# A quantized feed-forward kernel: weight transposes moved from TensorE to DMA, and the last turn of the first matmul run by token quarter

## What was changed

The weight tiles of turns 1 to 7 are transposed by a DMA from SBUF to SBUF that SyncE issues (`dma_start_transpose`, 128 x 1024 elements of 2 bytes, 28 tiles of `w1` and 32 of `w2`), straight to their final place, instead of by TensorE and a VectorE copy. The rows of `w2` are prepared earlier by one turn, two in the first turn. The last turn takes its 16 groups in another order, so that the first token quarters end first; the sums `TF1` to `TF4` are formed between its group maxima, the first three parts of block 0 are loaded early in it, and the other five (four of them into buffers of their own, `HF0`) after the eighth group. GpSimd scales half of block 0's parts, and the sums of block 0 are formed in another order.

```diff
+        HF0 = [words(X[5] + i * 1024, 1024).rearrange("p (i s) -> p i s", i=4) for i in range(4)]
-        W2B = [words(X[6] + 1024 + i * 512, 512).bitcast(BF16) for i in range(2)]
+        W2B = [words(X[6] + 1024 + i * 512, 512).bitcast(F16) for i in range(2)]
...
+        LAST_ORDER = ((0, 0), (1, 0), (0, 1), (1, 1), (2, 0), (3, 0), (2, 1), (3, 1),
+                      (0, 2), (1, 2), (2, 2), (3, 2), (0, 3), (1, 3), (2, 3), (3, 3))
...
+                def transpose_w1(m, slot, par):
+
+                    sp.wait_ge(w1_b, m + 1)
+                    ge(sp, mm1, RAMP_GELU + NG * (m - 3))
+                    sp.sem_inc(sp_steps, 1)
+                    sp.dma_start_transpose(W1S[slot], W1B[par]).then_inc(w1_tr[par], 16)
+
+                def transpose_w2(u, r, k):
+                    sp.wait_ge(w2_b, u + 1)
+                    sp.sem_inc(sp_steps, 1)
+                    sp.dma_start_transpose(W2T[:, 8 * k:8 * k + 8, bass.ds(r * P, P)], W2B[k % 2]
+                                           ).then_inc(w2_tr[k % 2], 16)
...
+                def turn_dma(q, jj):
+                    first = isinstance(q, int)
                     j = G0 * q + jj
+                    load_w1(j + 3, (jj + 3) % 2)
                     for tg in range(NG):
+                        store_h(j, tg, NG * (j - G0) + tg, tg)
+                        if tg == 0:
+                            transpose_w1(G0 * (q - 1) + jj + 2, (jj + 2) % G0, jj % 2)
+                        if first and tg in (1, 2):
+                            u = 2 * jj + tg - 1
+                            transpose_w2(u, u // 4, u % 4)
+                        if not first and tg == 1:
+                            transpose_w2(G0 * q + jj, q, jj)
+                        if first and tg == 2 and jj == 1:
+                            load_w2(1)
+                        if tg == 2 and jj == 3:
+                            load_w2(q + 1)
...
+                load_w1(NI - 1, 1)
+                for n, (jj, tg) in enumerate(LAST_ORDER):
+                    store_h(G0 * LAST_Q + jj, tg, NG * (NI - 2 * G0) + n, n % 4)
+                    if n == 0:
+                        transpose_w1(NI - G0 - 2, 2, 0)
+                    if n == 1:
+                        for s in h_st:
+                            sp.wait_ge(s, H_ST_LAST)
+                        for q8 in range(3):
+                            load_h_part(0, q8)
+                    if n == 2:
+                        transpose_w1(NI - G0 - 1, 3, 1)
...
+                    if 3 <= n < 7:
+                        transpose_w2(25 + n, 7, n - 3)
+                    if n == 7:
+                        for s in w2_tr:
+                            sp.wait_ge(s, 16 * 2 * NC)
+                        load_h_part(0, 3)
+                        sp.wait_ge(w2_b, 4 * NC)
+                        for q8 in range(4, 7):
+                            load_h_part(0, q8)
+                        for s in h_st[0:2]:
+                            sp.wait_ge(s, H_ST_LAST + 2 * 16)
+                        load_h_part(0, 7)
...
+                pool.wait_ge(h_coef, 1)
+                for q8 in (1, 3, 5, 7):
+                    pool.wait_ge(*h_part_ld(0, q8))
+                    nc.gpsimd.tensor_scalar(h_part(0, q8), h_part(0, q8), ish, MAGIC, ALU.mult, ALU.add
+                                            ).then_inc(hn0_pool, 1)
...
-                scale_h(0, range(8))
+                scale_h(0, (0, 2, 4, 6))
...
+                for n in range(NG * G0):
+                    if n < 2:
+                        prep_w1(NI - G0 - 2 + n, n, 2 + n, (NI - G0) // 2)
+                    if n == 15:
+                        w2_form(TF4, B21, TF2, 3)
+                    group_max(NG * (NI - 2 * G0) + n, n % 4)
+                    if n == 1:
+                        prep_w2(NC - 1)
...
+                    if n == 6:
+                        for s_ in w2_tr:
+                            dve.wait_ge(s_, 16 * 2 * NC)
+                    if n in (6, 7):
+                        w2_form(TF1, B12, B11, 2 * n - 12)
+                        w2_form(TF1, B12, B11, 2 * n - 11)
...
-                def w2_transpose(u, slot):
-                    pe.wait_ge(w2_b, u + 1)
-                    ge(pe, w2_ready, u - 1)
-                    transposes(lambda c: bank_t(4 + slot)[:, c, :], lambda c: W2B[slot][:, c * P:(c + 1) * P], NC,
-                               identb[:, :]).then_inc(w2_T, 1)
...
+                def group_product(q, jj, tg_, g, slot):
+                    pe.wait_ge(w1_tr[jj % 2], 16 * (2 * (q - 1) + jj // 2 + 1))
                     pe.wait_ge(gelu, RAMP_GELU + g - 1)
```

More of the change, by code:

```diff
@@ L215, in flamingo_wkv_ffn @@
         w1_ld = [sem(f"w1_ld{i}") for i in range(2)]
-        w1_inv, w1_b, w1_T = sem("w1_inv"), sem("w1_b"), sem("w1_T")
+        w1_inv, w1_b = sem("w1_inv"), sem("w1_b")
+        w1_tr = [sem(f"w1_tr{i}") for i in range(2)]
+        w2_tr = [sem(f"w2_tr{i}") for i in range(2)]
         w2_ld = sem("w2_ld")
-        w2_inv, w2_b, w2_T, w2_ready = (sem(n) for n in ("w2_inv", "w2_b", "w2_T", "w2_ready"))
+        w2_inv, w2_b = (sem(n) for n in ("w2_inv", "w2_b"))
         sw2_st, srow_ld, brow_ld = sem("sw2_st"), sem("srow_ld"), sem("brow_ld")
@@ L222, in flamingo_wkv_ffn @@
         hf_ld = [sem(f"hf_ld{i}") for i in range(4)]
-        hn_ready, hq_ready, mm2 = (sem(n) for n in ("hn_ready", "hq_ready", "mm2"))
+        hf0_ld = [sem(f"hf0_ld{i}") for i in range(4)]
+        hn_ready, hn0_pool, hq_ready, mm2 = (sem(n) for n in ("hn_ready", "hn0_pool", "hq_ready", "mm2"))
         hs_ready, w2f_ready = sem("hs_ready"), sem("w2f_ready")
@@ L240, in flamingo_wkv_ffn, with h_part, h_part_ld @@
         H_ORDER = (0, 4, 1, 5, 2, 6, 3, 7)
+        LAST_Q = NQ - 1
+        LAST_ORDER = ((0, 0), (1, 0), (0, 1), (1, 1), (2, 0), (3, 0), (2, 1), (3, 1),
+                      (0, 2), (1, 2), (2, 2), (3, 2), (0, 3), (1, 3), (2, 3), (3, 3))
+        H_ST_ALL = 2 * 16 * G0 + 16 * (NI - G0)
+        H_ST_LAST = 2 * 16 * G0 + 16 * G0 * (LAST_Q - 1)
+        def h_part(B, q8):
+            return HF0[q8 - 4] if isinstance(B, int) and B == 0 and q8 >= 4 else HF[q8 % 4]
+        def h_part_ld(B, q8):
+            if isinstance(B, int) and B == 0:
+                return (hf0_ld if q8 >= 4 else hf_ld)[q8 % 4], 16
+            return hf_ld[q8 % 4], 16 * (2 * B + q8 // 4)
         with nc.Block() as block:
@@ L312, in _, with load_w1, load_w2 @@
                 sp.dma_start(W2F, w2[0:P, :]).then_inc(w2_ld, 16)
+                transpose_w1(0, 0, 0)
                 store_ramp(7, 3)
-                def turn_dma(q, jj, last):
+                transpose_w1(1, 1, 1)
+                def load_w1(j, slot):
+                    sp.wait_ge(w1_b, j - G0 - 1)
+                    sp.dma_start(W1F[slot], w1[bass.ds(j * P, P), :]).then_inc(w1_ld[slot], 16)
+                def load_w2(r):
+                    sp.wait_ge(w2_b, 4 * r)
+                    sp.dma_start(W2F, w2[bass.ds(r * P, P), :]).then_inc(w2_ld, 16)
@@ L317, in turn_dma, with store_h @@
+                def store_h(j, tg, g, slot):
+                    sp.wait_ge(gelu, RAMP_GELU + g + 1)
+                    sp.dma_start(h_dram[4 * tg:4 * tg + 4, :, bass.ds(j, 1), :].rearrange("t p o s -> p t (o s)"),
+                                 HST[slot].rearrange("p (t s) -> p t s", t=4)).then_inc(h_st[slot], 16)
+                def turn_dma(q, jj):
+                    first = isinstance(q, int)
                     j = G0 * q + jj
[L318 to L321, removed]
+                    load_w1(j + 3, (jj + 3) % 2)
@@ L347, in _ @@
+                for jj in range(G0):
+                    turn_dma(1, jj)
+                with sp.Fori(2, NQ - 1) as q:
                     for jj in range(G0):
-                        turn_dma(q, jj, False)
+                        turn_dma(q, jj)
                 sp.wait_ge(h_st[3], 2 * 16 * G0)
@@ L353, in _ @@
                              ).then_inc(brow_ld, 16)
[L354 to L358, removed]
-                for s in h_st:
[L360 to L366, removed]
+                load_w1(NI - 1, 1)
[10 more added lines that the diff above has]
+                        transpose_w1(NI - G0 - 1, 3, 1)
+                        sp.wait_ge(w2_inv, NC)
+                        sp.dma_start(sw2_dram.rearrange("c p -> p c"), sw2[:, :],
+                                     allow_slow_non_contiguous=True).then_inc(sw2_st, 16)
+                    if 3 <= n < 7:
[10 more added lines that the diff above has]
+                        load_h_part(0, 7)
+                    if n == 9:
+                        sp.wait_ge(sw2_st, 16)
+                        sp.dma_start(SROW, sw2_dram.rearrange("(a c) p -> a (c p)", a=1).to_broadcast([P, D])
+                                     ).then_inc(srow_ld, 16)
+                for s in h_st:
+                    sp.wait_ge(s, H_ST_ALL)
                 sp.wait_ge(x2_st, 16 * 7)
@@ L371, in load_h @@
                 def load_h(B, q8):
```

(159 more changed lines are left out.)

63 lines of the change are left out of this document (22 added, 41 removed).

## What the kernel has to compute

```python
def _dyn_quant_linear(x, w, b):
    qx, sx = _quant_per_tensor(x)        # scale = max|x| / 127, over the whole tensor
    qw, sw = _quant_per_channel(w)       # scale = max|w| / 127, per row of w
    acc = jnp.matmul(qx.astype(jnp.int32), qw.T.astype(jnp.int32))
    return acc.astype(jnp.float32) * (sx * sw) + b

x = x + jnp.tanh(g_xattn[0]) * wkv(time_decay, time_first, layernorm(x), ctx)
h = gelu(_dyn_quant_linear(layernorm(x), w1, b1))
x = x + jnp.tanh(g_ffn[0]) * _dyn_quant_linear(h, w2, b2)
```

## Baseline

| | |
|---|---|
| median of 3 runs | 1328.16 us (1327.08 to 1328.95) |
| profiled execution, its own time | 1329.19 us |
| its span | 1327.1 us |
| PE (TensorE matmul) busy | 1084.8 us, 82% |
| DVE (VectorE) busy | 1015.5 us, 77% |
| ACT (ScalarE) busy | 627.9 us, 47% |
| POOL (GpSimd) busy | 394.4 us, 30% |
| DMA queue q1, share of 16 engines | 54.8% |

### Profiler output for the unedited kernel

One profiled execution on the slowest core, in us unless ns is written; L12 is line 12 of the kernel. 1 busy time (PEld: TensorE's weight loads), 2 busy tenths in 40 slices (PEclk: granted clock), 3 DMA queues, 4 the chain that ended last, 5 costly groups with the idle time before them and its releaser, 6 DMA issues.

```text
span 1327.1 us, 18096 instructions
## 1 busy us (share of the span) xinstructions
PE 1084.8 (82%) x5326; PEld 570.2 (43%) x5377; DVE 1015.5 (77%) x1318; ACT 627.9 (47%) x755; POOL 394.4 (30%) x352
## 2 busy tenths in 40 slices
PE   2655555555359799999999999975699999999998
PEld 1443444444235444444444444431244444444443
DVE  5999999999978655655656565647888788788883
ACT  3576677766569533333323333224354454453540
POOL 3554454545400122233223322321022131131221
PEclk9955555555569899999999999986799999999999
DMA  6333434243013465665657566839377677776862
GB/s 254 122 115 144 190 126 168 86 189 127 1 64 127 143 230 195 223 223 190 237 178 242 179 232 197 283 113 237 135 288 245 252 287 245 257 269 239 287 217 95
DMA packets 119920, 253.16 MB, mean 191 GB/s; under 512 B 7968, under 2 KB 73552, under 8 KB 118864
## 3 DMA queue, kind: packets, MB, share of 16 engines
q1 hardware_dynamic: 119888, 252.76, 54.8%
HBM read 152.07 MB, written 100.67 MB: 190 GB/s over the span
## 4 chain that ended last, share of the span: by engine, by line
PE 55%; DVE 22%; issue 9%; DMA 7%; POOL 3%; ACT 2%; DVEq 1%; SPq 0%; POOLq 0%; ACTq 0%
PE psum L1342 24%; PE psum L1311 20%; DVE arena L782 9%; DMA arena<-in_L_ffn_w_dram 5%; PE psum L1274 4%; PE psum L1355 4%; PE psum L1213 3%; DVE am L1011 2%; DVE mx L860 2%; DMA arena<-h_spill 2%; DVE bns L805 2%; DVE arena L787 1%; POOL arena L439 1%; DVE arena L1067 1%; POOL arena L441 1%
## 5 line engine op out<-in xcount | busy, mean ns | idle before, releaser
L1311 PE MATMUL psum<-arena 128*128 128x512 bf16 x1750 | 389.0, 380 | 2.2
L1342 PE MATMUL psum<-arena 128*128 128x512 f16 x1536 | 338.3, 382 | 11.8 <-ACT arena L747 10.3
L1213 PE MATMUL psum<-identf,arena 128*128 128x128 f32 x769 | 194.5, 425 | 171.8 <-DVE arena L787 80.4
L718 ACT ACTIVATE arena<-psum,cols,sc 128x1024 f32<-128x1024 f32 x112 | 135.0, 1205 | 296.8 <-PE psum L1311 294.5
L1311 PEld LDWEIGHTS psum<-arena 128*128 128x128 bf16 x1792 | 174.7, 98 | 206.3 <-issue 2.5
L1213 PEld LDWEIGHTS psum<-identf,arena 128*128 128x128 f32 x769 | 144.6, 219 | 221.3 <-DVE arena L787 99.2
L1342 PEld LDWEIGHTS psum<-arena 128*128 128x128 f16 x1536 | 151.0, 98 | 197.0 <-ACT arena L747 10.8
L1030 DVE TENSOR_REDUCE hmax<-arena 128x1024 f32 (+1 forms) x112 | 135.5, 1216 | 129.5 <-ACT arena L718 129.3
L730 ACT ACTIVATE arena<-arena,one 128x1024 f32<-128x1024 f32 x128 | 156.6, 1238 | 101.7 <-DMA arena<-h_spill 98.7
L546 POOL TENSOR_TENSOR arena<-arena 128x1024 f32<-128x1024 f32 x32 | 85.6, 2687 | 320.4 <-DMA arena<-x_spill 320.4
L782 DVE TENSOR_TENSOR_SCAN arena<-dec,psum 128x512 f32<-128x512 f32 x128 | 148.5, 1202 | 0.0
(11 more groups left out here) (115 smaller groups left out, 1008.6 us busy)
## 6 DMA issues: line engine op xcount, KB each, us to landing
arena<-h_spill SPq DMA_DIRECT2D x128, 512.0 KB, 4.6
h_spill<-arena SPq DMA_DIRECT2D x112, 512.0 KB, 2.9
arena<-in_ctx_dram SPq DMA_DIRECT2D x16, 1024.0 KB, 11.8
x_spill<-arena SPq DMA_DIRECT2D x8, 2048.0 KB, 6.6
arena<-in_L_ffn_w_dram SPq DMA_DIRECT2D x32, 512.0 KB, 4.3
arena<-in_L_ffn_w_dram SPq DMA_DIRECT2D x8, 2048.0 KB, 9.1
arena<-x_spill SPq DMA_DIRECT2D x32, 512.0 KB, 5.5
out_dram<-arena SPq DMA_DIRECT2D x32, 512.0 KB, 2.7
```

What stands on the lines that cost most here:

```text
L718: nc.scalar.activation(HST[tg].rearrange("p (a s) -> p a s", a=2), psum[:, 2 * (tg % 2):2 * (tg % 2) + 2, :], ACT.Gelu, scale=sc1[:, G0 + ...
L1213: last = nc.tensor.transpose(dst(i), src(i), ident)
L1311: last = nc.tensor.matmul(bank(2 * (tg_ % 2) + h), W1S[jj][:, c, :], xqT(2 * tg_ + h)[:, c, :], start=(c == 0), stop=(c == NC - 1))
L1342: last = nc.tensor.matmul(bank(k), lhs[:, i, :], rhs[:, i, :], start=(i == 0 and not onto), stop=(i == KH - 1), skip_group_check=onto)
```

## Forecast, written ahead of the run

The prediction took TensorE to bound the first matmul, 55.4 us of matmul in a 59 us turn. 1328 - 30 (transposes) - 24 (passage) = 1274 us, plus 3 us for waits: 1277 us, range 1256 to 1318 us.

## On the chip

Change in run time: -2.3%.

The changed kernel takes 1297.21 us (median of 4 runs, 1295.74 to 1298.55) against 1327.62 us before (4 runs, 1326.33 to 1328.95). The ratio is 0.9771, 95% interval 0.9754 to 0.9788: faster by 30 us. The span of the profiled execution fell by 33.2 us, from 1327.1 to 1293.9 us.

The account below looks back on a forecast made before the run.

Parts of the forecast that it names:

- 30 us from the transposes: First matmul: moving TensorE's transposes to DMA takes 4.4 us from each of seven turns, some 30 us, all on the path.
- 24 us from the passage between the two matmuls: Passage into block 0: loads and weight sums move inside the last turn; with a few small waits, 24 us gained.
- 3 us for waits: Around the last row of w2: 3 us of waits added to the 1274 us sum.
- TensorE will not wait for the DMA: First matmul: a group row of 14 us of slack remains, so TensorE is not expected to wait for DMA transposes.
- loads of block 0 (14.5 us): Passage: before the change block 0 waits for its loads, 14.5 us in one piece; these move inside the last turn.
- weight sums (9.2 us): Passage: before the change eight weight sums, 9.2 us, stand in front of block 0; these move inside the last turn.
- The forecast's own list: After the last maximum: scaling, rounding and block sums about 9 us, seven products of 3.45 us, some 5 us for the clock.
- 5 us for the clock: Passage, block 0's products: some 5 us more for a clock still low.
- The rival: DMA queue: 1,024 packets of 68 ns per transpose, queue at 125% of a turn, about 1390 us; slower given 0.13.

## Review

### Why the range held and the forecast lay 20 us too low

The main cause of the gain is that TensorE no longer transposes the weights during the first matmul. With transposes whose results are thrown away put back on it, 16 after each of 28 output tiles, the kernel took 1315.0 us instead of 1297.2 us, a loss of 20 us by the ratios to the kernel before, of the 30 us gained.

The forecast was 1277 us: 30 us from the transposes and 24 us from the passage between the two matmuls, less 3 us for waits. The range, up to 1318 us, held 1297.2 us; of a gain of 51 us, 30 came.

**The 30 us of transposes: right, with some luck in the sum.** The forecast took 4.4 us from each of seven turns. In the middle of the stage a turn went from 59.6 to 55.3 us, 4.3 us. From the first group to the last GELU it was 431.7 us and is 401.3 us, 30.4 us less, and the last GELU starts 27.7 us sooner (873.0 against 900.7 us), because the stage began 2.7 us later. The luck is that two things cancel which the forecast had not named. In the last turn TensorE had waited 9.0 us for GpSimd's rounding, and that wait went too. In its place came 5.7 us of waits for DMA transposes and 2.9 us behind GELU, none of them between 559 and 822 us, and a lowered clock behind the longest (granted at 0.68 from 831 to 838 us).

**"TensorE will not wait for the DMA": wrong at the ends of the stage, right in between.** TensorE waited 20.0 us for three DMA transposes (before, 21.8 us for GpSimd's rounding, in nine waits). The first wait, 14.3 us, stood where it had waited 7.5 us for GpSimd before. A third of it was the queue: the transpose stood behind a 2 MB load, and with the two exchanged it landed in 4.7 us instead of 9.4 us, the first group began 5.4 us sooner and the whole execution was 5.7 us shorter (1288.2 instead of 1293.9 us). The other two waits, 5.7 us, stood in the last turn. With the old order of its groups they were gone, but 6.2 us of waits behind GELU stood there instead.

**The passage, forecast at 24 us, gave 5.5: this is the term that was mis-sized.** From the last GELU to block 1 it was 59.1 us and is 53.6 us. The forecast named loads of block 0 (14.5 us) and weight sums (9.2 us) as what would leave the path, and that happened. Four things account for the 18.5 us missing.
- The forecast's own list did not come to 24 us. It had 9 us of scaling, rounding and sums, seven products of 3.45 us and 5 us for the clock behind the last maximum, 38.2 us. Before, 56.6 us had passed from the maximum over all to block 1, so the list gives 18.4 us, 5.6 us short. The 14.5 us load had begun at 896.3 us, 6.9 us before that maximum (903.2 us), while the first matmul still ran: that part could not be gained.
- VectorE is one queue. The weight sums stand between the group maxima of the last turn, and the last maximum waited behind them: the maximum over all starts 7.8 us after the last GELU instead of 2.5 us, 5.3 us lost. With three of the four sums moved out of the turn it was 2.5 us again; the sums then cost 11.6 us behind it, so inside the turn they still cost less.
- GpSimd, given half of block 0's scaling, began it 8.4 us after the scale was known. ScalarE would have done all of it in that time and 1.5 us more. With ScalarE scaling everything, the way from that maximum to block 1 was 6.7 us shorter (the kernel took 1288.4 us).
- GpSimd slows VectorE while both work. Four roundings beside its bias sums took 6.79 us, and four without it, at 908.6 us, 2.50 us. With the bias sums delayed as well, it was another 1.8 us shorter (1285.7 us).

From the maximum over all to block 1 the changed kernel takes 45.8 us, 7.6 us more than the list; without the last two faults it was 37.3 us, 0.9 us less than the list. So 5.6 + 5.3 + 7.6 us are the 18.5 us, and what the forecast had listed was, as a whole, priced right.

The clock is not one of the causes, since 5 us stood for it in the forecast. It was granted at 0.50 of full speed (1.2 GHz) from 890 to 905 us, after TensorE had stood idle, and at 0.78 from 905 to 910 us; up to 902.9 us TensorE waited for parts of block 0 anyway:

```profile
890.00:905.00 15.00, 5.92 (x14) 1.60 (x15) 13.38 (x11) 1.46 (x2) 11.28 (x6) 0.50 0.29 105
```

(Columns: the stretch, its length, then busy time and count of PE, PEld, DVE, ACT and POOL, granted clock, DMA share, GB/s.)

The chain that ended last shows block 0's last matmuls and then block 1's:

```profile
902.86 1.89 PE psum L1399 x4
904.75 21.98 PE psum L1386 x96
930.19 20.72 PE psum L1386 x96
```

Four matmuls took 1.89 us where a quarter of a product's 3.45 us is 0.86 us, and 96 took 21.98 us instead of 20.72 us: 2.3 us for the clock.

**The rival: right in the count, wrong in the price.** The prediction's strongest way to be slower was that a DMA transpose is cut into 1,024 packets of 68 ns each, which would load the queue to 125% and give about 1390 us. The DMA view of 620 to 780 us, the kernel before and then the changed one:

```profile
DMA packets 24739, 34.63 MB, mean 216 GB/s; under 512 B 912, under 2 KB 22947, under 8 KB 24355
q1 hardware_dynamic: 24739, 34.63, 64.3%
```

```profile
DMA packets 50498, 42.32 MB, mean 265 GB/s; under 512 B 25248, under 2 KB 48638, under 8 KB 50114
q1 hardware_dynamic: 50498, 42.32, 89.0%
```

Some 24,000 more packets under 512 bytes for 24 transposes are about 1,000 each, as the rival had it. The share rose from 64.3% to 89.0%. Of this, 5.0 points are the other transfers at the faster pace (59.6 / 55.3); the other 19.7% of 16 x 160 us over those packets is an estimate of 21 ns each, not 68 ns, or 1.3 us of all engines for one transpose. That left TensorE undisturbed in mid-stage, with the queue 11% short of full. The Trainium skill (DMA: Bandwidth & Descriptors, Latency and other measured facts) gives 261 GB/s for a DMA transpose with a non-contiguous middle dimension and some 350 to 400 GB/s for a contiguous one; by the estimate above, 256 KB in 1.3 us are 200 GB/s, below both.

**The reordered last turn: a small part.** With the old order, the late sums and loads, and the DMA transposes kept, the kernel took 1300.2 us, a ratio of 0.980 against 0.9771. So the order with early sums and loads is worth 4 us by the ratio, 6 us by the span. GpSimd scaled half of block 0 in both; without that fault the order was not tried.

The error was to price the passage by what left it. Part of what left had been hidden behind the first matmul, and what took its place, engine by engine, was priced at its busy time alone, without the place in VectorE's queue, GpSimd's late start, or the two engines disturbing each other.

### What to carry to other kernels

Where TensorE is the bound and the DMA queue has room, as here with 64% of it taken, moving transposes of two-byte tiles to DMA can pay; count the queue's share first, and issue the transpose that TensorE waits for ahead of large loads. When a load or a sum leaves a critical stretch, count as gain only the part of it that lay inside the stretch; then add up what is left and see whether both sums agree. Work moved ahead of a reduction that ends a stage must not stand before its last piece in the same engine's queue. Before part of a short critical stretch is given to a second engine, look when that engine can begin and whom it slows; here one engine alone was 6.7 us faster than two.

### What the runs showed of the hardware

- GpSimd began its next operation 8.8 us after the end of its reduction over partitions in the changed kernel and 9.6 us with other work first, while the reduction itself shows 0.38 us and its result was read within 0.1 us. Neither waited for data that the profile shows. In the other runs without such a wait it was 6.8 to 9.8 us: 6.8 and 7.0 in the two with most weight sums moved behind block 0's, 8.5 and 9.8 in the other two. The reason was not tried and stays open.
- A rounding to two bytes, or a sum of two two-byte tiles, on VectorE went from 0.69 us to 2.0 to 2.9 us beside a GpSimd sum of two tiles. The Trainium skill (GPSIMD Engine Reference, 1. Specifications) says that GpSimd shares its SBUF interfaces with VectorE's two-port modes and two-input operations; these runs agree for the sum of two tiles; that the rounding runs in such a mode none of them shows.
- SyncE's time for issuing one DMA transpose was 1.24 us at the least and 9.3 us at the most, the latter at 833.7 us, with the DMA engines' share at 1.21 from 831 to 838 us; an ordinary issue took 0.38 us.
